# A post-norm transformer layer on eight cores, rewritten around groups of 512 tokens and one list of TensorE work

## The chip, the cores and the metric

The kernel runs on one Trainium2 chip, the same program on each of its eight cores, and each core has one of eight sequences of 2048 tokens with 1024 features. No data goes from core to core. A core has TensorE (matrix products into eight PSUM banks of 128 x 512 float32), VectorE, ScalarE and GpSimd, and DMA queues, of which this kernel uses those of SyncE (SP) and GpSimd (POOL). In the profile the engines are PE, DVE, ACT, POOL and SP. The metric is the time of one execution on the slowest core, in microseconds (us).

## What is computed

The layer is attention inside blocks of 64 tokens, a layer norm without learned scale, a product with the signs of a weight, and a second layer norm:

```python
def _layernorm(x, axis=-1, eps=1e-5):
    m = jnp.mean(x, axis=axis, keepdims=True)
    v = jnp.var(x, axis=axis, keepdims=True)
    return (x - m) / jnp.sqrt(v + eps)
...
        q = (src @ Wq + bq).reshape(B, nb, bs, H, dk)
        k = (src @ Wk + bk).reshape(B, nb, bs, H, dk)
        v = (src @ Wv + bv).reshape(B, nb, bs, H, dk)
        scores = jnp.einsum('bnqhd,bnkhd->bhnqk', q, k) * dk ** (-0.5)
        probs = jax.nn.softmax(scores, axis=-1)
        out = jnp.einsum('bhnqk,bnkhd->bnqhd', probs, v).reshape(B, S, D)
        return out @ Wo + bo
...
        b_weight = jnp.sign(weight)
        return jnp.einsum('bsi,oi->bso', x, b_weight)
...
    x = _layernorm(x + _L0_attn_ref(x, L0_attn_Wq, L0_attn_bq, L0_attn_Wk, L0_attn_bk, L0_attn_Wv, L0_attn_bv, L0_attn_Wo, L0_attn_bo), axis=-1)
    x = _layernorm(x + _L0_ffn_ref(x, L0_ffn_weight), axis=-1)
```

B is 8, S 2048, D 1024, H 8 heads of dk 128 features, bs 64. All tensors are float32 in memory; the kernel's matrix products are in bfloat16.

## The kernel before

**Tiling.** The 2048 tokens of a core are worked off in eight groups of 256, each of two tiles of 128 tokens. Q and K are made with the features on the partitions (`q_fm`, `k_fm`): per 128 features, eight matmuls of 256 columns, one for each 128 rows of the weight (L378, 64 matmuls for Q and 64 for K in a group), and an eviction by ScalarE with the bias (L391). V is made with the tokens on the partitions, 512 columns at a time (L406, eviction L416). Two blocks of 64 tokens share a tile, so the scores of a tile are eight 128x128 matmuls (L448), of which half is of no use; a mask of -30000 is added by two more matmuls of 512 columns (`masku`, `maskv`, L453), and ScalarE takes the exponential of the whole 128x1024 straight from PSUM (L462), without a maximum. VectorE sums (L469), takes the reciprocal (L475) and multiplies (L480); a DMA on SP transposes the result into `probsT` (L488). Then follow PV (L504, evicted by two copies of 512 columns into `ao`, L513) and the output projection (L525), whose bias row, made once from bv, Wo and bo (`boeff`, sums at L436), is a ninth matmul (L530). VectorE adds x (L539) and squares (L554) and makes mean and variance in small operations (L560 to L581); ScalarE has Ln and Exp of the variance (L571), and the norm is written twice, in float32 by VectorE (`ln1`) and in bfloat16 by ScalarE (L591). A DMA transposes the latter into `ln1fm`, which is the stationary operand of the sign product (L614); VectorE adds (L624), the second norm is made in the same way, and the result is stored.

**Loads.** x is loaded on the POOL queue twice per group, in bfloat16 (`x_bf`) and in float32 (`x_tm`); a DMA on SP transposes the first into `x_fm` (L353). Each weight is one load of the whole matrix on the POOL queue, in the order x of group 0, wq, wk, wv, wo, sign weight; a tile is one buffer, so the first matmul of Q waits for all of wq. The sign weight goes through Sign on ScalarE (L328), and its transpose through eight DMAs on SP (L336).

**What sets the order.** Each engine works through a list that the program writes once. `Plan.stage` puts an operation on its engine's list and works out its waits from the buffers that it reads and writes. A wait on another engine is a semaphore. Between two operations of one engine it makes a wait only where the second reads what the first wrote, or writes what it read; two that write different parts of one buffer have none, unless the buffer says `waw`:

```python
        for b in reads:
            need(b.w, selfwait=True)
        for b in writes:
            need(b.w, selfwait=b.waw)
```

Each DMA queue has three semaphores in turn, and a DMA waits until the last one on its semaphore has landed. PSUM is two pools of three banks (`next_bank`) and two banks for the scores (`psc`). In a steady group TensorE's list is: Q and K of the next group, the sign product of the first tile, scores of the next group's first tile, sign product and scores of the second tiles, V of the next group, PV, output projection of both tiles.

## Time and profile before

| | us |
|---|---|
| three runs, slowest core of each | 451.07, 448.61, 447.53 |
| median | 448.61 |
| span of the profiled execution (core 2, the slowest) | 449.3 |
| spans of all eight cores in that execution | 442.0 to 449.3 |
| TensorE busy in the span | 342.2 |
| VectorE, ScalarE, GpSimd busy | 168.3, 137.7, 27.4 |

The profiled execution's own time is its span, 449.3 us, from the first instruction to the last of the slowest core. Busy time is the time in which an engine has an instruction in work; for TensorE that depends on its clock, which the profile gives as a granted clock, 1.00 for the full 2.4 GHz and 0.50 for 1.2 GHz. "Idle before" in a row is the time the engine stood still before the instruction, with what ended it.

### The profile page before, as it was taken

The page shows a single profiled execution, that of the slowest core. Times are in us where ns is not written, and L with a number is a line of the kernel's source. Part 1 is how long each engine was busy: PE and PEld are TensorE (multiplying, and loading weights), DVE is VectorE, ACT ScalarE, POOL GpSimd, SP SyncE. Part 2 cuts the span into 40 slices and gives each one's busy share as a digit, 9 for nine tenths or more (in the row PEclk, how much of TensorE's full clock was granted, in tenths as well). Part 3 has the DMA queues.
Part 4 walks back from the last instruction along what each step waited for, and adds up shares of the span by engine and source line. Part 5 has one row for each costly group of instructions (what it writes and reads, how often), then busy time and mean ns, then how long its engine had stood idle before and what let it go on. Part 6 is the DMA issues. An engine that isn't in the chain of part 4 may idle for free.

```text
span 449.3 us, 6072 instructions; the slowest of 8 cores (442.0 to 449.3 us)
## 1 busy us (share of the span) xinstructions
PE 342.2 (76%) x2128; PEld 198.6 (44%) x2128; DVE 168.3 (37%) x400; ACT 137.7 (31%) x269; POOL 27.4 (6%) x44
## 2 busy tenths in 40 slices
PE   0003918689519999999999999989999999996450
PEld 0002803328304477438545844764386448442110
DVE  5000004131105642744366156327542752464323
ACT  0000602234701425325340723252335317241100
POOL 3001012100000010010001000000100000000000
PEclk9999976998869999999999999999999999998665
DMA  7999969992471482165246413841572431133002
GB/s 96 175 181 180 208 103 127 146 191 95 92 142 23 72 230 53 35 157 139 48 93 143 140 25 70 236 48 23 127 180 47 76 113 36 24 37 117 6 18 94
DMA packets 71168, 46.55 MB, mean 104 GB/s; under 512 B 59847, under 2 KB 59873, under 8 KB 71138
## 3 DMA queue, kind: packets, MB, share of 16 engines
q0 software_dynamic: 11952, 31.47, 31.8%
q1 hardware_dynamic: 59186, 14.70, 20.6%
q8 instruction: 17, 0.28, 0.3%
q14 instruction: 13, 0.11, 0.1%
HBM read 37.77 MB, written 8.39 MB: 103 GB/s over the span
## 4 chain that ended last, share of the span: by engine, by line
PE 58%; DMA 26%; ACT 4%; issue 4%; SPq 3%; DVE 3%; POOL 1%; DVEq 0%; ACTq 0%; POOLq 0%
PE pb L378 19%; PE pb L614 14%; PE pb L525 11%; PE pb L406 8%; DMA wv_sb<-wv 6%; DMA wq_sb<-wq 4%; DMA masku<-mask_scratch 3%; DMA sws_sb<-wf 3%; DMA ln1fm<-ln1bf 3%; SPq L336 2%; PE psc L453 2%; PE pb L530 2%; DMA x_bf<-x 2%; DMA probsT<-probsn 2%; PE psc L448 2%
## 5 line engine op out<-in xcount | busy, mean ns | idle before, releaser
L378 PE MATMUL pb<-x_fm,wq_sb 128*128 128x256 bf16 x512 | 60.2, 281 | 43.3 <-DMA x_fm<-x_bf 43.3
L614 PE MATMUL pb<-swt_sb,ln1fm 128*128 128x512 bf16 x256 | 64.8, 411 | 24.9 <-DMA ln1fm<-ln1bf 14.3
L378 PEld LDWEIGHTS pb<-x_fm,wq_sb 128*128 128x128 bf16 x512 | 50.9, 101 | 52.0 <-issue 44.9
L525 PE MATMUL pb<-wo_sb,ao_sb 128*128 128x512 bf16 x256 | 62.0, 386 | 0.5
L378 PE MATMUL pb<-x_fm,wk_sb 128*128 128x256 bf16 x512 | 59.1, 276 | 3.7 <-ACT k_fm L391 3.7
L406 PE MATMUL pb<-wv_sb,x_fm 128*128 128x512 bf16 x256 | 57.9, 385 | 0.0
L378 PEld LDWEIGHTS pb<-x_fm,wk_sb 128*128 128x128 bf16 x512 | 50.2, 99 | 11.1 <-issue 3.9
L391 ACT ACTIVATE q_fm<-pb,bcol 128x256 bf16<-128x256 f32 x64 | 26.7, 470 | 86.6 <-PE pb L378 86.6
L614 PEld LDWEIGHTS pb<-swt_sb,ln1fm 128*128 128x128 bf16 x256 | 25.8, 104 | 59.8 <-issue 37.3
L624 DVE SCALAR_TENSOR_TENSOR r<-pb,ln 128x512 f32<-128x512 f32 x32 | 21.5, 688 | 79.1 <-PE pb L614 79.1
L469 DVE TENSOR_REDUCE ssum<-probsn 128x8 f32<-128x1024 bf16 x16 | 19.5, 1220 | 76.7 <-ACT probsn L462 76.7
L462 ACT ACTIVATE probsn<-psc 128x1024 bf16<-128x1024 f32 x16 | 16.4, 1024 | 80.9 <-PE psc L453 80.9
L406 PEld LDWEIGHTS pb<-wv_sb,x_fm 128*128 128x128 bf16 x256 | 24.7, 99 | 31.3 <-issue 3.7
L525 PEld LDWEIGHTS pb<-wo_sb,ao_sb 128*128 128x128 bf16 x256 | 22.9, 99 | 30.4 <-issue 8.4
L539 DVE SCALAR_TENSOR_TENSOR r<-pb,x_tm 128x512 f32<-128x512 f32 x32 | 22.0, 689 | 32.8 <-PE pb L530 32.8
L416 ACT CAST v_tm<-pb 128x512 bf16<-128x512 f32 x32 | 18.7, 585 | 34.7 <-PE pb L406 34.7
L391 ACT ACTIVATE k_fm<-pb,bcol 128x256 bf16<-128x256 f32 x64 | 25.1, 470 | 9.9 <-PE pb L378 9.9
L448 PE MATMUL psc<-k_fm,q_fm 128*128 128x128 bf16 x128 | 13.3, 231 | 11.1 <-DMA maskv<-mask_scratch 9.8
L737 POOL DMA_DIRECT2D y<-outb x7 | 5.1, 722 | 269.0 <-DVE r L539 269.0
L480 DVE SCALAR_TENSOR_TENSOR probsn<-probsn,rden 128x1024 bf16<-128x1024 bf16 x16 | 19.6, 1225 | 1.7
L513 ACT CAST ao_sb<-pb 128x512 bf16<-128x512 f32 x32 | 16.8, 604 | 7.4 <-PE pb L504 7.4
L591 ACT ACTIVATE ln1bf<-r,ngm,istd 128x1024 bf16<-128x1024 f32 x14 | 16.6, 1233 | 3.4 <-DVE ngm L581 3.4
(84 smaller groups left out, 204.9 us busy)
## 6 DMA issues: line engine op xcount, KB each, us to landing
x_tm<-x POOLq DMA_DIRECT2D x8, 1024.0 KB, 6.6
y<-outb POOLq DMA_DIRECT2D x7, 1024.0 KB, 5.0
x_bf<-x POOLq DMA_DIRECT2D x8, 512.0 KB, 8.5
wq_sb<-wq POOLq DMA_DIRECT2D x1, 2048.0 KB, 20.0
wk_sb<-wk POOLq DMA_DIRECT2D x1, 2048.0 KB, 32.6
wv_sb<-wv POOLq DMA_DIRECT2D x1, 2048.0 KB, 25.0
wo_sb<-wo POOLq DMA_DIRECT2D x1, 2048.0 KB, 26.6
sws_sb<-wf POOLq DMA_DIRECT2D x8, 256.0 KB, 6.9
```

Of the source, the lines that this page charges most:

```text
L378: last = e.matmul(bank[:, mi * GTOK:(mi + 1) * GTOK], wt[:, kk * D + m * 128: kk * D + (m + 1) * 128], x_fm[:, slot * 2048 + kk * GTOK: sl ...
L391: return e.activation(dst[:, m * GTOK:(m + 1) * GTOK], bank[:, mi * GTOK:(mi + 1) * GTOK], AF.Identity, bias=bcol[:, boff + m:boff + m + 1 ...
L406: last = e.matmul(bank[:, 0:512], x_fm[:, slot * 2048 + kk * GTOK + s * 128: slot * 2048 + kk * GTOK + (s + 1) * 128], wv[:, kk * D + hf * ...
L416: return e.copy(v_tm[:, s * 1024 + hf * 512: s * 1024 + (hf + 1) * 512], bank[:, 0:512])
L448: e.matmul(psc[:, h * 128:(h + 1) * 128], q_fm[:, h * GTOK + s * 128: h * GTOK + (s + 1) * 128], k_fm[:, h * GTOK + s * 128: h * GTOK + (s ...
L469: return e.reduce_sum(ssum[:, s * H:(s + 1) * H], probsn[:, s * 1024:(s + 1) * 1024].rearrange("p (h k) -> p h k", h=H), axis=AX.X)
L480: return e.scalar_tensor_tensor(probsn[:, s * 1024:(s + 1) * 1024], probsn[:, s * 1024:(s + 1) * 1024], 1.0, bass.AP(rden, s * H, [[2 * H, ...
L513: return e.copy(ao[:, s * 1024 + half * 512: s * 1024 + (half + 1) * 512], bank[:, 0:512])
L525: e.matmul(bank[:, 0:512], ao[:, s * 1024 + kk * 128: s * 1024 + (kk + 1) * 128], wo[:, kk * D + hf * 512: kk * D + (hf + 1) * 512], start ...
L539: return e.scalar_tensor_tensor(r1[:, off:off + 512], bank[:, 0:512], 1.0, x_tm[:, slot * 2048 + off: slot * 2048 + off + 512], op0=ALU.mu ...
L614: last = e.matmul(bank[:, 0:512], ln1fm[:, kk * GTOK + s * 128: kk * GTOK + (s + 1) * 128], swt[:, kk * D + hf * 512: kk * D + (hf + 1) * ...
L624: return e.scalar_tensor_tensor(r1[:, off:off + 512], bank[:, 0:512], 1.0, ln1[:, off:off + 512], op0=ALU.mult, op1=ALU.add, accum_out=rsu ...
```

## The change

The kernel is written anew; what it computes stays the same.

- **Layout from the host.** x comes a second time, transposed and by groups of 512 tokens (`xp`), the sign weight transposed (`wft`), and the biases of Q, K and V as columns (`bc`). The DMA transposes of x and of the sign weight are gone.
- **Groups of 512 tokens.** There are four; Q and K are 512 columns to a matmul.
- **Start.** The first group's Q, K and V run with the 128 rows of a weight as the outer loop and all eight PSUM banks as accumulators (`qk_stream`, `v_stream`), so each matmul waits for one slice of the weight and one of x. The slices are loaded in that order on the POOL queue, with eight semaphores. The banks are then evicted by ScalarE and VectorE in turn.
- **One list of work.** The remaining 72 pieces of Q, K and V (eight matmuls of 512 columns and one eviction each) are "units" that `fill(n)` puts between the other work. After the start the kernel goes through 16 tiles of 128 tokens; in turn `it` stand the scores and the first half of the softmax of tile it+1, one unit, PV of tile it, the second half of the softmax of it+1, the sign product and second norm of tile it-2, the output projection and first norm of tile it, and `quota` - 1 further units (four in turns 0 to 10, one later).
- **Softmax.** No mask. Per bank and per block of 64 tokens VectorE takes the maximum over the block's own 64 keys and subtracts it (eight operations on 64 partitions x 256 elements), ScalarE takes the exponential of 128x512, VectorE sums, takes the reciprocal and multiplies into the two diagonal blocks of `pn`, whose other parts are zero from the start.
- **Biases.** That of V is added where PV is evicted, in eight activations of 128 columns (one per head) in place of two copies of 512; that of the projection is added to the residual by GpSimd ahead of time (`add_bo`).
- **First norm.** Only the mean is subtracted (`cbf`, and `ngm1` in the following sum); the scale drops out in the second norm, whose epsilon is multiplied by variance + epsilon (`e1`). Mean and variance come from BN_STATS and BN_AGGR on VectorE.
- **Sign weight.** Eight chunks in float32 on the SP queue, by way of two staging slots (`stg`), each with a Sign on ScalarE; they stand in the lists of SP and ScalarE behind the second half of the softmax of tile 0.
- **Waits.** `Plan.stage` now makes a wait for every dependence between two operations of one engine, except on TensorE. Two writes of different parts of one buffer count as a dependence.

TensorE's list in a steady stretch. Before, from the sign product of a group's second tile to the projection of the next group's first (L614 sign product, L448 and L453 scores and mask, L406 V, L504 PV, L525 and L530 projection and bias row):

```order
L614 MATMUL pb<-swt_sb,ln1fm 128x512 x16
L448 MATMUL psc<-k_fm,q_fm 128x128 x4
L453 MATMUL psc<-maskv,masku 128x512
L448 MATMUL psc<-k_fm,q_fm 128x128 x4
L453 MATMUL psc<-maskv,masku 128x512
L406 MATMUL pb<-wv_sb,x_fm 128x512 x32
L504 MATMUL pb<-probsT,v_tm 128x128 x16
L525 MATMUL pb<-wo_sb,ao_sb 128x512 x8
L530 MATMUL pb<-boeff,ones_bf 128x512
```

After, from the scores of one tile to the units behind the projection of the tile before it (L307 scores, L235 units of Q and K, L370 PV, L441 sign product, L394 projection):

```order
L307 MATMUL pb<-k_fm,q_fm 128x128 x8
L235 MATMUL pb<-x_fm,wq_sb 128x512 x8
L370 MATMUL pb<-pT,v_tm 128x128 x8
L441 MATMUL pb<-swt,cfm 128x512 x16
L394 MATMUL pb<-wo_sb,ao 128x512 x16
L235 MATMUL pb<-x_fm,wk_sb 128x512 x32
```

Before, V of a whole group (32 matmuls) stood between the scores and PV, and PV of two tiles ahead of their projections; now one unit stands between the scores of a tile and PV of the tile before it, the sign product of another tile between PV and the projection, and four units behind the projection.

ScalarE's list around PV, with the semaphores that each operation waits for. Before (two exponentials, V, PV evictions, second norm):

```order
L462 ACTIVATE probsn<-psc 128x1024 [waits sem_pe,sem_sp3]
L462 ACTIVATE probsn<-psc 128x1024 [waits sem_pe,sem_sp]
L416 CAST v_tm<-pb 128x512 [waits sem_pe] x4
L513 CAST ao_sb<-pb 128x512 [waits sem_pe] x4
L713 ACTIVATE lnv<-varr,epsc 128x2 [waits sem_dve]
L717 ACTIVATE istd<-lnv 128x2 [waits sem_act]
```

After (L336 exponential, L271 a unit's eviction, L379 PV evictions, L461 to L471 second norm, L422 centring):

```order
L336 ACTIVATE pex<-sms 128x512 [waits sem_dve]
L271 CAST v_tm<-pb 128x512 [waits sem_pe]
L379 ACTIVATE ao<-pb,bcol 128x128 [waits sem_pe]
L379 ACTIVATE ao<-pb,bcol 128x128 [waits sem_act] x3
L379 ACTIVATE ao<-pb,bcol 128x128 [waits sem_act,sem_pe]
L379 ACTIVATE ao<-pb,bcol 128x128 [waits sem_act] x3
L461 ACTIVATE lnv<-mv,e 128x1 [waits sem_dve]
L464 ACTIVATE rstd<-lnv 128x1 [waits sem_act]
L471 ACTIVATE xr<-xr,nmr,rstd 128x1024 [waits sem_act,sem_dve]
L422 ACTIVATE cbf<-xr,ngm 128x1024 [waits sem_dve,sem_sp7]
```

In place of two copies per tile that wait for TensorE alone there are eight activations, of which seven wait for the one before them on ScalarE itself (`sem_act`); ahead of them stand the exponential of the next tile, which waits for VectorE, and a unit's eviction.

ScalarE's list where the sign weight is made. Before (L416 and L513 evictions of V and PV of group 0, L328 Signs, L391 evictions of Q of group 1):

```order
L513 CAST ao_sb<-pb 128x512 [waits sem_pe] x4
L328 ACTIVATE sws_sb<-sws_sb 128x1024 [waits sem_gp]
L328 ACTIVATE sws_sb<-sws_sb 128x1024 [waits sem_gp2]
L328 ACTIVATE sws_sb<-sws_sb 128x1024 [waits sem_gp3]
L328 ACTIVATE sws_sb<-sws_sb 128x1024 [waits sem_gp]
L391 ACTIVATE q_fm<-pb,bcol 128x256 [waits sem_pe]
```

After (L201 Signs; L223 evictions of units, L336 exponential of tile 1, L379 PV of tile 0):

```order
L201 ACTIVATE swt<-stg 128x1024 [waits sem_sp3]
L201 ACTIVATE swt<-stg 128x1024 [waits sem_sp4]
L201 ACTIVATE swt<-stg 128x1024 [waits sem_sp5]
L201 ACTIVATE swt<-stg 128x1024 [waits sem_sp6]
L201 ACTIVATE swt<-stg 128x1024 [waits sem_sp7]
L201 ACTIVATE swt<-stg 128x1024 [waits sem_sp0]
L201 ACTIVATE swt<-stg 128x1024 [waits sem_sp1]
L201 ACTIVATE swt<-stg 128x1024 [waits sem_sp2]
L223 ACTIVATE q_fm<-pb,bcol 128x512 [waits sem_act,sem_pe] x4
L336 ACTIVATE pex<-sms 128x512 [waits sem_dve]
L223 ACTIVATE k_fm<-pb,bcol 128x512 [waits sem_pe]
L379 ACTIVATE ao<-pb,bcol 128x128 [waits sem_pe]
```

The Signs stood in two lots behind the PV evictions of group 0; now all eight stand ahead of them, and ahead of four evictions and the exponential of tile 1, each with a wait for its own load on SP.

The diff, cut to its core (`...` marks what is left out; lines of before are given for `Plan.stage` and the main loop alone):

```diff
-        def need(tag, selfwait=False):
+        def need(tag):
             if tag is None:
                 return
-            e2, v = tag
-            if e2 == sem:
-                if selfwait and eng in ("act", "dve") and v > self.flushed[eng]:
-                    waits[eng] = max(waits.get(eng, 0), v)
-                    self.flushed[eng] = v
+            s2, v = tag
+            if s2 == "pe" and eng == "pe":
                 return
...
+            if self.floor[eng].get(s2, 0) < v:
+                waits[s2] = max(waits.get(s2, 0), v)
...
         for b in reads:
-            need(b.w, selfwait=True)
+            need(b.w)
         for b in writes:
-            need(b.w, selfwait=b.waw)
-            for e2, v in b.readers.items():
-                need((e2, v), selfwait=True)
...
+            need(b.w)
+            for tag in b.readers.items():
+                need(tag)
...
+        def load_wf(k):
+            s = k % NSTG
+            P.stage("sp", lambda e: e.dma_start(
+                stg[:, s * D:(s + 1) * D], w_h["wft"][k * 128:(k + 1) * 128, :]),
+                writes=[Bstg[s]])
+            P.stage("act", lambda e: e.activation(
+                swt[:, k * D:(k + 1) * D], stg[:, s * D:(s + 1) * D], AF.Sign),
+                reads=[Bstg[s]], writes=[Bswt[k]])
+
...
+            if eng == "act":
+                P.stage("act", lambda e: e.activation(
+                    dst[:, off:off + GTOK], pb[i][:, :], AF.Identity,
+                    bias=bcol[:, bo + m:bo + m + 1], scale=1.0),
...
+        def qk_stream(n, g):
+            for k in range(NK):
+                for m in range(8):
+                    P.stage("pe", lambda e, k=k, m=m: qk_mm(e, n, g, m, k, m),
+                            reads=[Bw[n][k], Bxfm[g % 2][k]], writes=[Bpb[m]])
+            for m in range(8):
+                qk_evict(n, g, m, m, "dve" if m % 2 else "act")
...
+            P.stage("pe", mm, reads=[Bq[g], Bk[g]], writes=[Bpb[SB[0]], Bpb[SB[1]]])
...
+        def softmax_a(t):
+            for hb in range(2):
+                for b in range(2):
+                    r = slice(b * BS, (b + 1) * BS)
+                    src = pb[SB[hb]][r, :].rearrange(
+                        "p (h k) -> p h k", h=4)[:, :, b * BS:(b + 1) * BS]
+                    P.stage("dve", lambda e, r=r, hb=hb, src=src: e.reduce_max(
+                        smx[r, hb * 4:(hb + 1) * 4], src, axis=AX.X),
+                        reads=[Bpb[SB[hb]]], writes=[Bmx])
...
+                    P.stage("dve", lambda e, r=r, hb=hb, src=src: e.tensor_tensor(
+                        sms[r, hb * 256:(hb + 1) * 256].rearrange(
+                            "p (h k) -> p h k", h=4), src,
+                        smx[r, hb * 4:(hb + 1) * 4].unsqueeze(2).broadcast_to([BS, 4, BS]),
+                        ALU.subtract),
+                        reads=[Bpb[SB[hb]], Bmx], writes=[Bsms])
+            P.stage("act", lambda e: e.activation(
+                pex[:, :], sms[:, :], AF.Exp, scale=SCALE),
+                reads=[Bsms], writes=[Bpex])
+
+        def softmax_b(t):
+            s = t % 2
+            P.stage("dve", lambda e: e.reduce_sum(
+                ssum[:, :], pex[:, :].rearrange("p (h k) -> p h k", h=H), axis=AX.X),
+                reads=[Bpex], writes=[Bssum])
+            P.stage("dve", lambda e: e.reciprocal(rden[:, :], ssum[:, :]),
...
+            for b in range(2):
+                r = slice(b * BS, (b + 1) * BS)
+                P.stage("dve", lambda e, r=r, b=b: e.tensor_tensor(
+                    pn[r, s * D:(s + 1) * D].rearrange(
+                        "p (h k) -> p h k", h=H)[:, :, b * BS:(b + 1) * BS],
+                    pex[r, :].rearrange("p (h k) -> p h k", h=H),
+                    rden[r, :].unsqueeze(2).broadcast_to([BS, H, BS]), ALU.mult),
+                    reads=[Bpex, Brden], writes=[Bpn[s]])
...
+                P.stage("pe", mm, reads=[Bv[t % NV], BpT[s]], writes=[Bpb[i]])
+                for hh in range(4):
+                    h = half * 4 + hh
+                    P.stage("act", lambda e, h=h, hh=hh, i=i: e.activation(
+                        ao[:, s * D + h * 128: s * D + (h + 1) * 128],
+                        pb[i][:, hh * 128:(hh + 1) * 128], AF.Identity,
+                        bias=bcol[:, 2 * NK + h:2 * NK + h + 1], scale=1.0),
+                        reads=[Bpb[i], Bbc], writes=[Bao[s]])
...
+                P.stage("pe", mm, reads=[Bao[s]] + Bw["wo"], writes=[Bpb[i]])
+                o = xs * D + hf * 512
+                P.stage("dve", lambda e, o=o, i=i: e.tensor_tensor(
+                    xr[:, o:o + 512], pb[i][:, :], xr[:, o:o + 512], ALU.add),
+                    reads=[Bpb[i], Bxr[xs]], writes=[Bxr[xs]])
+                P.stage("dve", lambda e, o=o, hf=hf: e.bn_stats(
+                    st[:, hf * 6:(hf + 1) * 6], xr[:, o:o + 512]),
+                    reads=[Bxr[xs]], writes=[Bst[0]])
...
+            P.stage("act", lambda e: e.activation(
+                cbf[:, s * D:(s + 1) * D], xr[:, xs * D:(xs + 1) * D],
+                AF.Identity, bias=ngm1[:, f:f + 1], scale=1.0),
+                reads=[Bxr[xs], Bng1[f]], writes=[Bcbf[s]])
+            c = t % 3
+            P.stage("sp", lambda e: e.dma_start(
+                cfm[:, c * D:(c + 1) * D].rearrange("p (c f) -> p c f", c=8),
+                cbf[:, s * D:(s + 1) * D].rearrange("p (c f) -> p c f", c=8),
+                transpose=True), reads=[Bcbf[s]], writes=[Bcfm[c]])
...
+                xr[:, o:o + 512], xr[:, o:o + 512], ngm1[:, f:f + 1], pb[i][:, :],
+                op0=ALU.add, op1=ALU.add),
+                reads=[Bpb[i], Bxr[xs], Bng1[f]], writes=[Bxr[xs]])
+            P.stage("dve", lambda e: e.bn_stats(
+                st[:, 12 + hf * 6:12 + (hf + 1) * 6], xr[:, o:o + 512]),
...
+                xr[:, xs * D:(xs + 1) * D], xr[:, xs * D:(xs + 1) * D],
+                AF.Identity, bias=nmr[:, :], scale=rstd[:, :]),
+                reads=[Bxr[xs], Bnmr, Brstd], writes=[Bxr[xs]])
+            P.stage("sp", lambda e: e.dma_start(
+                y_h[t * TOK:(t + 1) * TOK, :], xr[:, xs * D:(xs + 1) * D]),
+                reads=[Bxr[xs]])
...
-        emit_xfm(0)
-        emit_qk(0, 0)
-        emit_qk(0, 1)
-        emit_scores_s(0, 0)
...
-            emit_loads(g + 1)
-            emit_xfm(g + 1)
-            emit_v(g)
...
-            emit_oproj(g)
-            if g == 0:
-                emit_sws_sign(0, 4)
...
+        for k in range(NK):
+            load_x(0, k, k + 1)
+            load_w("wq", k)
+        for k in range(NK):
+            load_w("wk", k)
+        for k in range(NK):
+            load_w("wv", k)
+        load_x(1, 0, 4)
+        load_x(1, 4, 8)
+        for k in range(NK):
+            load_w("wo", k)
...
+        qk_stream("wq", 0)
+        qk_stream("wk", 0)
+        v_stream(0)
+        load_x(2, 0, 8)
+        load_xr(0)
+        load_xr(1)
+        scores(0)
+        softmax_a(0)
...
+        fill(1)
+        softmax_b(0)
+        fill(3)
+        for k in range(NK):
+            load_wf(k)
+        add_bo(0)
+        fill(4)
+        quota = [5] * 11 + [2] * 5
+        for it in range(NT):
+            if it + 2 < NT:
+                load_xr(it + 2)
+            if it + 1 < NT:
+                add_bo(it + 1)
...
+                scores(it + 1)
+                softmax_a(it + 1)
+            n = quota[it]
+            fill(1)
...
+            pv(it)
+            if it + 1 < NT:
+                softmax_b(it + 1)
+            if it >= 2:
+                ffn(it - 2, 0)
+                ffn(it - 2, 1)
+                ln2(it - 2)
+            else:
+                fill(1)
+            oproj(it)
+            ln1(it)
+            fill(n - 1)
+        for t in (NT - 2, NT - 1):
+            ffn(t, 0)
+            ffn(t, 1)
+            ln2(t)
...
+    xp = np.ascontiguousarray(
+        x.reshape(8, NG, GTOK, NK, 128).transpose(0, 1, 4, 3, 2))
```

## Rows read from the trace of the kernel before

**Rows 1.** The page, busy time, share of the span and instructions of each engine.

```profile
PE 342.2 (76%) x2128; PEld 198.6 (44%) x2128; DVE 168.3 (37%) x400; ACT 137.7 (31%) x269; POOL 27.4 (6%) x44
```

**Rows 2.** Windows by stage: length, busy time of each engine, clock, DMA share.

```profile
core 2: us, PE busy (x) PEld busy (x) DVE busy (x) ACT busy (x) POOL busy (x), PEclk, DMA share, GB/s
0.00:41.40 41.40, 0.01 (x1) 0.04 (x2) 6.25 (x36) 0.00 (x0) 5.86 (x11) 1.00 1.01 158
41.40:161.40 120.00, 88.07 (x513) 50.02 (x514) 28.65 (x58) 37.94 (x67) 9.63 (x16) 0.86 0.73 126
161.40:404.80 243.40, 237.19 (x1567) 142.78 (x1566) 117.94 (x260) 95.26 (x192) 10.16 (x15) 1.00 0.41 92
404.80:449.30 44.50, 16.95 (x51) 5.74 (x50) 15.44 (x46) 4.47 (x10) 1.71 (x3) 0.67 0.18 59
```

**Rows 3.** Chain of waits, one steady pass: start, us, what.

```profile
202.42 14.13 PE pb L378 x128
...
225.94 7.03 PE pb L406 x32
...
233.98 0.66 PE pb L504 x8
...
243.40 14.13 PE pb L378 x128
```

**Rows 4.** Groups by line and shape: busy us, mean ns; idle before, releaser.

```profile
L391 ACT ACTIVATE k_fm<-pb,bcol 128x256 bf16<-128x256 f32 x64 | 25.1, 470 | 9.9 <-PE pb L378 9.9
...
L469 DVE TENSOR_REDUCE ssum<-probsn 128x8 f32<-128x1024 bf16 x16 | 19.5, 1220 | 76.7 <-ACT probsn L462 76.7
L416 ACT CAST v_tm<-pb 128x512 bf16<-128x512 f32 x32 | 18.7, 585 | 34.7 <-PE pb L406 34.7
...
L591 ACT ACTIVATE ln1bf<-r,ngm,istd 128x1024 bf16<-128x1024 f32 x14 | 16.6, 1233 | 3.4 <-DVE ngm L581 3.4
L462 ACT ACTIVATE probsn<-psc 128x1024 bf16<-128x1024 f32 x16 | 16.4, 1024 | 80.9 <-PE psc L453 80.9
...
L328 ACT ACTIVATE sws_sb<-sws_sb 128x1024 bf16<-128x1024 bf16 x8 | 7.8, 1055 | 0.0
...
L571 ACT ACTIVATE lnv<-varr,epsc 128x2 f32<-128x2 f32 x7 | 2.0, 292 | 0.0
...
L436 DVE TENSOR_TENSOR boeff<-pb,bo_row 1x512 bf16<-1x512 f32 x2 | 1.4, 679 | 6.7 <-PE pb L427 6.7
```

**Rows 5.** Timeline of VectorE, two dependent small operations: start, us, instruction.

```profile
205.62 0.16 DVE L560 TENSOR_TENSOR msum<-rsum 128x2 f32<-128x2 f32 x1
205.89 0.16 DVE L564 TENSOR_TENSOR msq<-msum 128x2 f32<-128x2 f32 x1
```

**Rows 6.** Timeline of TensorE after two idle times, and SP's transposes before the first.

```profile
73.04 5.56 SPq L488 DMA_TRANSPOSE probsT<-probsn  x2
...
88.48 1.01 PE L504 MATMUL pb<-probsT,v_tm 128*128 128x128 bf16 x8 [3.84 <-DMA probsT<-probsn]
89.29 3.16 PE L525 MATMUL pb<-wo_sb,ao_sb 128*128 128x512 bf16 x8
...
92.70 1.90 PE L525 MATMUL pb<-wo_sb,ao_sb 128*128 128x512 bf16 x8
...
300.19 3.61 PE L614 MATMUL pb<-swt_sb,ln1fm 128*128 128x512 bf16 x16 [1.66 <-DMA ln1fm<-ln1bf]
```

**Rows 7.** Window behind the idle time of 3.84 us, columns as in rows 2.

```profile
88.50:91.50 3.00, 3.00 (x14) 1.60 (x15) 0.00 (x0) 2.34 (x4) 0.71 (x1) 0.50 1.07 281
```

**Rows 8.** Chain of waits, its first load and its tail.

```profile
2.79 20.01 DMA wq_sb<-wq
...
410.42 3.07 DMA ln1fm<-ln1bf
413.62 6.53 PE pb L614 x16
...
439.63 3.35 DMA y<-outb
```

1012 lines of the change are left out of this document (306 added, 706 removed).

## The prediction

> **What bounds the kernel now.** I read the busy shares first, then the stages, then the chain of waits inside one stage, and last the durations of single instructions. TensorE leads with 342.2 us of 449.3 [rows 1], but that is a mean over unlike stages. Cut in four [rows 2], it is: 41.4 us in which TensorE has one instruction and the DMA engines are full; 120.0 us in which it is busy 88.1 and its clock is at 0.86; 243.4 us of steady passes, 97% busy at full clock; and 44.5 us of tail with 17.0 busy at 0.67. One steady pass of 256 tokens goes from 202.42 to 243.40, so 41.0 us, or 20.5 per 128 tokens [rows 3], and in the chain of waits it is TensorE nearly throughout. So there are about 170 us outside the steady passes in which TensorE does little, and that is where a redesign can win; inside them it can win only what leaves TensorE, and lose what makes TensorE wait.
>
> **What leaves TensorE.** A matmul of 512 columns costs 0.22 us in a row of its like (32 in 7.03) [rows 3], and 128 of 256 columns cost the same 14.13 as 64 of 512 would. Per 256 tokens the mask (4 matmuls of 512 columns) and the bias row of the output projection (4) go: 8 x 0.22, or 1.8 us, 14 in all. The transposes of x and of the sign weights leave the DMA queues too, as those arrive transposed from the host. The work left per 128 tokens is scores 0.65 (taken from the like 8 matmuls of PV, 0.66), PV 0.66, feed-forward 3.52, output projection 3.52, and 5 filler units of 8 matmuls, 8.8: 17.15 us a pass, if nothing waits.
>
> **What a pass waits for.** The order on TensorE is scores(t+1), one unit, PV(t), feed-forward(t-2), output projection(t), four units. The projection needs all of `ao`, which ScalarE evicts, and ScalarE takes exp(t+1) before these evictions, and exp needs eight VectorE operations behind the new scores. I walk one pass from the start of its scores, at 0.
> VectorE: 512 elements take 0.68 and 1024 take 1.22 [rows 4], so 1.06 ns an element, and 256 take 0.41. All eight write `smx` or `sms`, so each waits for the one before; such a dependent step starts 0.10 after the end of the last (205.62 + 0.16 to 205.89) [rows 5]. Eight cost 8 x 0.51 = 4.1, from 0.75 to 4.85.
> The Trainium skill, page "VectorE: DVE Perf Modes", section "The DRAIN you can't avoid", says that a semaphore after each operation costs nothing extra. The trace shows the 0.10 [rows 5]; by the page the pass would be 0.8 shorter and the total about 10 us less.
> ScalarE: exp over 512, hand-over 0.10 and 0.585 (like L416), ends at 5.55. The unit's eviction of Q or K with a bias of 512 columns: 0.470 for 256 (L391) and 256 more at 0.86 ns (L416 against L462), 0.69, ends at 6.25. Eight evictions of 128 columns with a bias lie between 0.292 (2 columns, L571) and 0.470 (256): 0.38 each. Each writes `ao` and so waits for the one before, 0.10 (in the order before, L513 waits for TensorE alone): 8 x 0.48 = 3.84, until 10.1. With a hand-over, the projection starts at 10.2.
> TensorE is through with feed-forward at 0.65 + 1.76 + 0.66 + 3.52 = 6.6. **So it waits 3.6 us in each pass**, for work that ended long before in the old order. Projection and four units, 48 x 0.22 = 10.56, end the pass at 20.8.
> The clock adds to it. After an idle time of 3.84 us the granted clock stood at 0.50 (1.2 GHz), and eight PV matmuls took 1.01 against 0.66 and eight of the projection 3.16 against 1.90: 1.6 lost [rows 6, 7]. After 1.66 us of idle time 16 matmuls took 3.61, and nothing was lost [rows 6]. The wait here, 3.6, is nearest to the first: I take 1.5, with bounds 0 and 1.6. **A pass is 22.3 us**, longer than the 20.5 of now, though it holds less work, since passes 0 to 10 also do the Q, K and V of later groups. What SP carries is covered: the transpose of `pn` is queued about 8.2 into a pass, lands some 3 to 4 later (3.07) [rows 8] and is wanted at the next PV, at 24.7; `cfm` is wanted two passes later; without this cover a transpose would cost its 3 us in each pass.
>
> **The head.** All weights came in one after the other before; wq landed at 22.8 (2.79 + 20.01) [rows 8] with half a group of x, 2.6 MB written. The Q stream needs 3.15 MB: 27 us at that rate, 22 at the 158 GB/s of [rows 2], and I take 27. It starts with the first slices instead of at 41.4. K and V are then bound by TensorE: 64 matmuls, 14.1, and a changeover. Eight banks are evicted by ScalarE and VectorE in turn, and each eviction writes the one `Bq` or `Bk`, so they form a chain, 4 x 0.79 + 4 x 0.78 = 6.3; 1.5 of it lie in the end of the stream and 1.8 in the row of matmuls that it delays, so 3 us each. V ends at 27 + 2 x 17.1 = 61 (57 to 66 by the other load rate and a clock loss at each changeover).
> Scores(0) wait 2 for banks 6 and 7. Maximum, difference and exp take 5.5, sum, reciprocal and two products 2.6, so `pn` is ready at 71, and its transpose is queued. Behind it on SP stand the loads of the sign weights, of two staging slots, each of which is freed by a Sign on ScalarE. The transpose meets wo, x and residual rows still loading; two such transposes, issued from 73.04, landed at 88.4 under such load [rows 6], so it lands between 75 and 83: 79. A round of two slots is a 0.5 MB transfer like the last store, 3.35 [rows 8], a Sign of 1.06 (L328) and hand-overs of 0.3: 4.7, and four of them end at 98 if they start when the transpose lands, at 92 if the first loads land with it. I take 96. All this time ScalarE stands in front of a Sign, and behind it in its queue are four evictions, exp(1) and the evictions of PV(0); TensorE runs out of banks at about 80 (its eight units and scores(1) are done by then, and the second half of PV(0) needs the bank of unit 5). After the Signs: 4 x 0.79, exp 0.6, a unit 0.7, PV 3.84, so the first projection starts at 104.4, and pass 1 at 104.4 + 10.56 + 1.5 = 116.5. POOL's loads and its bias additions run ahead of their use and have six residual slots; I cost them at nothing, and a bias addition that were late would hold the projection's first VectorE operation.
>
> **The end.** Passes 1 to 10: 10 x 22.3, to 339.5. From pass 11 on there are two units each, and VectorE's own chain is longer than TensorE's: 4.1 + 0.8 (exp) + 2.6 + 3.1 (feed-forward: two sums and two statistics of 512, bounded by L436 as no row has BN_STATS) + 0.3 + 0.8 (Ln 0.29, Exp taken alike, hand-overs) + 0.3 + 3.1 (projection) + 0.8, and 0.9 in which it waits for the projection: 16.8; three of them to 389.9. From the scores of pass 14: its projection ends at 16; ScalarE evicts PV(15) only behind the centring of tile 14, so the last projection runs from 23.1 to 28.3 at a partly lowered clock; statistics 2.2, centring 1.25 (L591), transpose 3.07, feed-forward 6.5 at half clock [rows 8], statistics and second norm 4.3, store 3.35, 0.7 around it: 50 (16 + 7.1 + 5.2 + 2.2 + 1.25 + 3.07 + 6.5 + 4.3 + 3.35 + 0.7). **The sum is 440** against the profiled span of 449.3; the median of the runs, 448.61, is the same within 0.2%, so I leave it there.
>
> **The rivals.** (A) TensorE doesn't wait, or keeps its clock. If the clock stays up, 11 passes gain 1.5 and the tail 3: 420. If the evictions pass without the 0.10 and the small operations are nearer to 0.3, the wait is gone and a pass is 17.2; ten of them gain 51, and the first pass and the tail the 4 of a clock that stays: 385. For it speaks that short gaps in the steady passes cost no clock; against it that every step of the chain has its row. Chance 0.20.
> (B) Slower: the chain to the projection is longer than I priced. No row shows a VectorE operation on 64 partitions of strided PSUM, nor a ScalarE eviction that waits for its neighbour. From 0.7 us more per pass, 13 passes, it is no faster than before; with 0.6 for each of the 16 steps it is 1.7 more, so 462. For it speaks that ScalarE and VectorE both carry more, smaller instructions than now; chance 0.23.
> (C) The head doesn't stream: slices of x with rows of 2 KB, as no row shows, may load at half the speed of rows of 4 KB, and the transpose and the sign weights come later by the same 8 to 12 us: 450. Chance 0.05; it mostly adds to B.
>
> **How the numbers follow.** My forecast, 440, has 0.52, with its own range 428 to 452. What a measurement of this kernel can tell from no change is about 1%, 444 to 453. Of the forecast 0.30 lies below, 0.19 within, 0.03 above. With A, faster is 0.50; with a little of B and C, within 1% is 0.23; slower is 0.27. The range leaves out the empty end of A and the far end of B: 412 to 466.
>
> **What would show it.** The steady passes should be 21 to 23.5 us from scores to scores, with TensorE waiting 3 to 4 us before each first projection matmul, put down to ScalarE's `ao`, and a granted clock below 1.00 right behind. The first matmul should stand before 10 us, V end at about 61, and a gap of more than 10 us lie before the first projection, with ScalarE waiting for `stg`. I am wrong if the passes are at 17 to 18, if the chain of waits names VectorE's statistics in the first eleven, or if the Signs are over by 85.

## The result, and the profile after

The changed kernel takes 463.27 us (median of 4 runs, 462.25 to 463.70) against 449.17 us of the kernel before in the same comparison. The ratio is 1.0295, 95% interval 1.0235 to 1.0354; it goes by the fast runs alone, since one of the four fell into the slower of the chip's two states, and the plain medians give 1.031. The kernel is 3% slower, where 2% faster was forecast. The profiled execution has a span of 461.5 us on core 4.

The page, busy time of each engine, answers to [rows 1]:

```profile
PE 335.0 (73%) x1506; PEld 147.5 (32%) x1536; DVE 203.4 (44%) x413; ACT 161.6 (35%) x301; POOL 70.1 (15%) x80
```

VectorE and ScalarE have become busier by 35 and 24 us, GpSimd by 43; TensorE is busy for about as long as before, though it has less work. The windows by stage, columns as in [rows 2]: the first Q, K and V; from there to the scores at the start of turn 1; turns 1 to 10; turns 11 to 13; the rest.

```profile
0.00:76.20 76.20, 52.59 (x189) 20.26 (x192) 8.52 (x11) 8.29 (x13) 22.54 (x46) 0.89 0.95 145
76.20:138.20 62.00, 33.32 (x150) 14.90 (x154) 16.20 (x34) 22.40 (x34) 12.51 (x10) 0.78 0.51 140
138.20:357.90 219.70, 180.84 (x855) 82.06 (x872) 117.56 (x244) 92.54 (x178) 29.73 (x21) 0.90 0.29 75
357.90:407.30 49.40, 38.31 (x191) 17.60 (x193) 34.74 (x71) 20.88 (x44) 5.28 (x3) 0.90 0.26 60
407.30:461.50 54.20, 29.97 (x126) 12.63 (x127) 26.38 (x55) 17.52 (x34) 0.00 (x0) 0.78 0.23 68
```

TensorE starts at 11.6 us instead of 41.4, but of the 138 us up to turn 1 it is idle for 52. A turn takes 22.0 us (219.7 by 10), its clock at 0.90 in the mean, where [rows 2, 3] had 20.5 us for 128 tokens at 1.00. One turn in the timeline (start, length, engine, line, operation, count, and in brackets the idle time before with its releaser):

```profile
204.32 0.61 PE L307 MATMUL pb<-k_fm,q_fm 128*128 128x128 bf16 x8
205.04 2.00 DVE L322 TENSOR_REDUCE smx<-pb 64x4 f32<-64x256 f32 x4 [5.23 <-PE pb L307]
206.94 3.62 PE L441 MATMUL pb<-swt,cfm 128*128 128x512 bf16 x16
207.14 2.00 DVE L330 TENSOR_TENSOR sms<-pb,smx 64x256 f32<-64x256 f32 x4
209.23 0.63 ACT L336 ACTIVATE pex<-sms 128x512 bf16<-128x512 f32 x1 [3.96 <-DVE sms L330]
209.77 0.67 ACT L223 ACTIVATE q_fm<-pb,bcol 128x512 bf16<-128x512 f32 x1
210.34 3.63 ACT L379 ACTIVATE ao<-pb,bcol 128x128 bf16<-128x128 f32 x8
214.12 6.23 PE L394 MATMUL pb<-wo_sb,ao 128*128 128x512 bf16 x16 [3.56 <-ACT ao L379]
```

The chain reads from top to bottom: scores, four maxima, four differences, exponential, a unit's eviction, eight PV evictions, and only then the projection, for which TensorE has been free 3.56 us. Its 16 matmuls then take 6.23 us in place of the 3.62 of the 16 above them: the granted clock of this stretch (the last but two of the columns of [rows 2]) is 0.57, so most of it ran at 1.2 GHz.

```profile
214.12:220.36 6.24, 6.24 (x17) 2.26 (x18) 3.25 (x7) 1.74 (x3) 0.00 (x0) 0.57 0.34 95
```

At the start, the timeline shows three things: Q's last row ends at 34.55, each of K and V waits for evictions before it runs freely, and TensorE stands still for 22.2 us while SP loads the sign weight.

```profile
32.66 1.89 PE L235 MATMUL pb<-x_fm,wq_sb 128*128 128x512 bf16 x8 [1.69 <-DMA wq_sb<-wq]
33.18 1.28 ACT L223 ACT_TABLE_LOAD   x1 [33.18 <-PE pb L235]
41.59 14.31 PE L235 MATMUL pb<-x_fm,wk_sb 128*128 128x512 bf16 x56 [0.34 <-DVE q_fm L228]
61.54 14.57 PE L263 MATMUL pb<-wv_sb,x_fm 128*128 128x512 bf16 x56 [0.34 <-DVE k_fm L228]
...
87.78 23.48 SPq L198 DMA_DIRECT2D stg<-wft  x8
...
117.09 0.59 PE L370 MATMUL pb<-pT,v_tm 128*128 128x128 bf16 x4 [22.20 <-ACT q_fm L223]
125.07 1.86 PE L394 MATMUL pb<-wo_sb,ao 128*128 128x512 bf16 x4 [4.02 <-ACT k_fm L223]
```

### The profile page after: what moved, and what is told of

It reads as the page before. It is cut to its first block, busy times and chain, and to the rows that moved or that the text cites. A ratio compares the mean times of both kernels' runs of the same rounds, so it can differ in the third digit from the quotient of the medians.

```text
span 461.5 us, 5288 instructions; the slowest of 8 cores (453.1 to 461.5 us)
## 1 busy us (share of the span) xinstructions
PE 335.0 (73%) x1506; PEld 147.5 (32%) x1536; DVE 203.4 (44%) x413; ACT 161.6 (35%) x301; POOL 70.1 (15%) x80
## 4 chain that ended last, share of the span: by engine, by line
PE 43%; DVE 17%; ACT 15%; DMA 11%; issue 9%; POOL 1%; DVEq 1%; ACTq 1%; SPq 0%; POOLq 0%
PE pb L394 18%; PE pb L235 14%; ACT ao L379 9%; PE pb L263 8%; DMA wq_sb<-wq 6%; DVE sms L330 6%; DVE smx L322 6%; DMA stg<-wft 5%; ACT q_fm L223 2%; PE pb L441 1%; PE pb L307 1%; ACT k_fm L223 1%; DVE st L405 1%; DVE xr L402 1%; ACT swt L201 1%
## 5 line engine op out<-in xcount | busy, mean ns | idle before, releaser
L394 PE MATMUL pb<-wo_sb,ao 128*128 128x512 bf16 x252 | 85.1, 509 | 61.1 <-ACT ao L379 53.1
L235 PE MATMUL pb<-x_fm,wq_sb 128*128 128x512 bf16 x249 | 60.0, 394 | 17.3 <-DMA wq_sb<-wq 16.9
L394 PEld LDWEIGHTS pb<-wo_sb,ao 128*128 128x128 bf16 x256 | 30.5, 124 | 115.6 <-issue 105.6
L235 PE MATMUL pb<-x_fm,wk_sb 128*128 128x512 bf16 x252 | 61.7, 396 | 4.2 <-ACT q_fm L223 2.3
L441 PE MATMUL pb<-swt,cfm 128*128 128x512 bf16 x247 | 59.4, 392 | 4.0 <-DMA cfm<-cbf 3.4
L322 DVE TENSOR_REDUCE smx<-pb 64x4 f32<-64x256 f32 x64 | 27.0, 422 | 69.4 <-PE pb L307 64.0
L379 ACT ACTIVATE ao<-pb,bcol 128x128 bf16<-128x128 f32 x128 | 47.0, 367 | 11.3
L213 POOL TENSOR_TENSOR xr<-xr,bo_b 128x1024 f32<-128x1024 f32 x16 | 37.7, 2355 | 22.2 <-DMA xr<-x 22.0
L422 ACT ACTIVATE cbf<-xr,ngm 128x1024 bf16<-128x1024 f32 x16 | 18.4, 1148 | 64.6 <-DVE e L418 64.6
L235 PEld LDWEIGHTS pb<-x_fm,wq_sb 128*128 128x128 bf16 x256 | 25.4, 101 | 48.7 <-issue 22.5
L235 PEld LDWEIGHTS pb<-x_fm,wk_sb 128*128 128x128 bf16 x256 | 25.4, 100 | 37.4 <-issue 11.2
L441 PEld LDWEIGHTS pb<-swt,cfm 128*128 128x128 bf16 x256 | 25.1, 101 | 32.6 <-issue 7.6
L336 ACT ACTIVATE pex<-sms 128x512 bf16<-128x512 f32 x16 | 10.1, 629 | 58.4 <-DVE sms L330 58.4
L330 DVE TENSOR_TENSOR sms<-pb,smx 64x256 f32<-64x256 f32 x64 | 27.0, 422 | 7.0 <-DVE smx L322 0.5
L223 ACT ACTIVATE k_fm<-pb,bcol 128x512 bf16<-128x512 f32 x28 | 19.1, 681 | 24.3 <-PE pb L235 20.0
L448 DVE SCALAR_TENSOR_TENSOR xr<-xr,ngm,pb 128x512 f32<-128x512 f32 x32 | 23.9, 747 | 8.1 <-PE pb L441 5.3
L370 PE MATMUL pb<-pT,v_tm 128*128 128x128 bf16 x128 | 10.1, 222 | 22.2 <-ACT q_fm L223 22.2
```

What stands on the lines that cost most here:

```text
L213: P.stage("pool", lambda e: e.tensor_tensor(xr[:, s * D:(s + 1) * D], xr[:, s * D:(s + 1) * D], bo_b[:, :], ALU.add), reads=[Bxr[s], Bbo], ...
L223: P.stage("act", lambda e: e.activation(dst[:, off:off + GTOK], pb[i][:, :], AF.Identity, bias=bcol[:, bo + m:bo + m + 1], scale=1.0), rea ...
L235: return e.matmul(pb[i][:, :], w_sb[n][:, k * D + m * 128: k * D + (m + 1) * 128], x_fm[:, off:off + GTOK], start=(k == 0), stop=(k == NK ...
L322: P.stage("dve", lambda e, r=r, hb=hb, src=src: e.reduce_max(smx[r, hb * 4:(hb + 1) * 4], src, axis=AX.X), reads=[Bpb[SB[hb]]], writes=[Bmx])
L330: P.stage("dve", lambda e, r=r, hb=hb, src=src: e.tensor_tensor(sms[r, hb * 256:(hb + 1) * 256].rearrange("p (h k) -> p h k", h=4), src, s ...
L379: P.stage("act", lambda e, h=h, hh=hh, i=i: e.activation(ao[:, s * D + h * 128: s * D + (h + 1) * 128], pb[i][:, hh * 128:(hh + 1) * 128], ...
```

## The experiments

Where no interval stands, a kernel ran once, beside the kernel before on the same chip; the time of that one is given with it (448.1 is a median of seven, the others are single runs). The changed kernel's own 463.3 us is from the comparison above. The kernel before took 448.1 to 452.1 us in these comparisons, so a difference of less than some 4 us between two of them says little.

**The turn: waits between neighbours.** The first kernel gives each maximum, each difference and each PV eviction a buffer of its own in `Plan.stage`; the order stays.

```diff
-        Bmx, Bsms, Bpex, Bssum, Brden = (Buf() for _ in range(5))
+        Bmx = [Buf() for _ in range(4)]
+        Bsms = [Buf() for _ in range(4)]
...
-        Bao = [Buf() for _ in range(2)]
+        Bao = [[Buf() for _ in range(H)] for _ in range(2)]
```

> The four maxima, the four differences and the eight PV evictions of a tile write buffers of their own, so the waits between neighbours of one engine go; the order stays. Theory S (the added waits between neighbours make the chain long): 0.09 us for each of 15 steps, 1.4 us of the 3.5 us wait go, a turn is 20.0 to 20.6 us and the time 440 to 445 us. Rival (VectorE and ScalarE need the 0.09 us between any two operations, with or without a semaphore): the chain keeps its 8 x 0.53 and 8 x 0.45 us, a turn stays at 22.0 and the time at 463 us.

Measured: 422.8 us (before: 452.1). A turn is 18.14 us (145.11 us from the scores at 156.76 to those at 301.87, eight turns). The same rows as above, in its timeline, and a window over the eight turns:

```profile
211.91 1.78 DVE L324 TENSOR_REDUCE smx<-pb 64x4 f32<-64x256 f32 x4 [2.69 <-PE pb L309]
213.72 1.78 DVE L332 TENSOR_TENSOR sms<-pb,smx 64x256 f32<-64x256 f32 x4
216.70 2.16 ACT L381 ACTIVATE ao<-pb,bcol 128x128 bf16<-128x128 f32 x8
219.00 3.61 PE L396 MATMUL pb<-wo_sb,ao 128*128 128x512 bf16 x16 [1.58 <-ACT ao L381]
...
156.76:301.87 145.11, 131.92 (x691) 62.92 (x704) 98.45 (x200) 67.08 (x143) 25.00 (x19) 1.00 0.40 93
```

The eight evictions take 2.16 us instead of 3.63, the VectorE steps 1.78 instead of 2.00 for four. The rival falls, and theory S was too small: 2.0 us of the wait went, and with only 1.5 to 1.8 left the projection's 16 matmuls take 3.61 us and the granted clock is 1.00, so the clock's loss went too.

In the trace an eviction of 128 columns takes 0.388 us in the mean, and one starts every 0.25 without waits; with a wait on the one before it one starts every 0.46 (0.367 long). So each wait costs 0.2 us: the gap of 0.09 that it opens and the overlap of a little over 0.1 that it closes. The Trainium skill, page "ScalarE: Activation LUTs", section "What ACT_TABLE_LOAD costs", says that activations back to back overlap by some 93 ns and that one with a bias column takes 280 ns and 0.833 ns per column, an estimate of 0.39 us here. The trace agrees with the length; the overlap is 0.11 to 0.16 us here.

On VectorE four operations differ by 0.22 us, 0.07 for each of three waits. The Trainium skill, page "VectorE: DVE Perf Modes", section "The DRAIN you can't avoid", says that a semaphore after each VectorE operation costs nothing extra, as measured on eight `tensor_copy`. By that, taking the waits away would save nothing, so the 0.8 us a pass that the prediction drew from the page do not follow from it; for these operations the measurement decides for 0.07 us each.

The PV evictions alone:

> Only the eight PV evictions write buffers of their own; the waits between the softmax's maxima and differences stay. If the waits on ScalarE are what counted (3.63 us for eight with waits, 2.16 without): TensorE's wait falls from 3.5 to 2.0 us and the clock holds for part of the projection, a turn is 18.6 to 19.8 us, the time 428 to 440 us. If those on VectorE count as much: a turn above 20.5 us, the time above 445 us.

Measured: 437.9 us (before: 448.1), a turn of 20.4 us.

```profile
200.17 2.17 ACT L379 ACTIVATE ao<-pb,bcol 128x128 bf16<-128x128 f32 x8
202.48 5.30 PE L394 MATMUL pb<-wo_sb,ao 128*128 128x512 bf16 x16 [2.09 <-ACT ao L379]
...
202.48:207.78 5.30, 5.30 (x17) 2.06 (x18) 3.93 (x7) 1.12 (x3) 0.00 (x0) 0.68 0.25 49
```

The wait fell by 1.5 us as expected, but the clock still dropped behind 2.0 to 2.5 us of wait, in all of turns 2 to 11 (0.68 in the stretch shown), and cost 1.7 us (5.30 against 3.61); the turn came out longer than expected, and the time within the expected band. So of the 40 us that the waits cost, some 25 went with ScalarE's alone, and 15 more with VectorE's once ScalarE's were gone. VectorE's alone were not taken away, so what they would bring by themselves is not shown.

**The turn: the order.** The exponential is staged behind the PV evictions.

```diff
 def softmax_a(t):
-            P.stage("act", lambda e: e.activation(
-                pex[:, :], sms[:, :], AF.Exp, scale=SCALE),
...
 def softmax_b(t):
+            P.stage("act", lambda e: e.activation(
+                pex[:, :], sms[:, :], AF.Exp, scale=SCALE),
```

> ScalarE's exponential of the next tile stands behind the PV evictions instead of ahead of them; nothing else moves. Theory O (order): TensorE's wait of 3.5 us ahead of each projection comes from the chain scores, eight VectorE operations, exponential that stands ahead of the evictions; then the evictions start some 2.9 us into a turn and end at about 6.6, the wait falls below 0.7 and a turn from 22.0 to 17.3 to 18.7 us, the time from 463 to 415 to 425 us. Theory W (work): the eight evictions of 3.6 us are themselves the wait; then 2 us or more of it stay and a turn is above 20 us, the time above 440 us.

Measured: 447.8 us (before: 452.1), two turns of 17.1 us at first, then 18.6 to 24.1 us, with waits of 0.5 to 2.6 us ahead of the projection and, in six turns, of 0.5 to 2.7 inside PV. Neither theory holds as put: the time is theory W's, and the wait does not come from the eight evictions by themselves. The timeline of a later turn shows where ScalarE stands:

```profile
219.59 0.62 ACT L339 ACTIVATE pex<-sms 128x512 bf16<-128x512 f32 x1
220.31 0.69 DVE L342 TENSOR_REDUCE ssum<-pex 128x8 f32<-128x512 bf16 x1 [4.65 <-ACT pex L339]
...
227.68 1.24 ACT L471 ACTIVATE xr<-xr,nmr,rstd 128x1024 f32<-128x1024 f32 x1 [0.43 <-DVE nmr L467]
...
231.47 1.15 ACT L422 ACTIVATE cbf<-xr,ngm 128x1024 bf16<-128x1024 f32 x1 [2.55 <-DVE e L418]
232.52 0.67 ACT L223 ACTIVATE k_fm<-pb,bcol 128x512 bf16<-128x512 f32 x1
...
236.34 3.66 ACT L379 ACTIVATE ao<-pb,bcol 128x128 bf16<-128x128 f32 x8
239.89 0.62 ACT L339 ACTIVATE pex<-sms 128x512 bf16<-128x512 f32 x1
```

The unit evictions and the PV evictions now stand behind the centring (`cbf`), which waits for VectorE's sums, and these stand behind the sums of the softmax, which wait for the exponential of the turn before (219.59): a loop through both engines, 20.3 us from one exponential to the next (239.89). The next kernel cuts it, with the centring staged behind the PV evictions of the next turn:

```diff
             pv(it)
+            if it > 0:
+                centre(it - 1)
             if it + 1 < NT:
```

> The changed kernel with the exponential behind the PV evictions (as in the first experiment) and, in addition, the centring of a tile behind the PV evictions of the next turn instead of ahead of that turn's units. Theory L (with the exponential moved, a turn became a loop: exponential, second half of the softmax, feed-forward sums, second norm, projection sums, centring, unit evictions, PV evictions, exponential, some 20 us around): with the centring taken out of it the loop is cut, TensorE's wait ahead of the projection falls below 0.7 us, a turn is 17.1 to 18.0 us and the time 405 to 420 us. Rival (the eight PV evictions of 3.6 us remain the wait): a turn stays above 19.5 us and the time above 438 us.

Measured: 412.1 us (before: 448.1); ten turns from 133.92 to 310.37 take 17.6 us each, the wait is 0.5 to 1.4 us in turns 2 to 10, and all 15 projections behind the first have 3.61 us.

```profile
227.84 3.61 PE L394 MATMUL pb<-wo_sb,ao 128*128 128x512 bf16 x16 [1.05 <-ACT ao L379]
```

Theory L holds for the turn and the time, though the wait stays above its 0.7 us in five of these nine turns. With it holds theory O in this form: the eight evictions, still 3.6 us long, hide for the most part when they stand early enough.

**The turn: the maximum.**

```diff
-                    P.stage("dve", lambda e, r=r, hb=hb, src=src: e.reduce_max(
...
-            P.stage("act", lambda e: e.activation(
-                pex[:, :], sms[:, :], AF.Exp, scale=SCALE),
+                    P.stage("act", lambda e, r=r, hb=hb, src=src: e.activation(
+                        pex[r, hb * 256:(hb + 1) * 256].rearrange(
+                            "p (h k) -> p h k", h=4), src, AF.Exp, scale=SCALE),
```

> The changed kernel without the maximum and the difference: ScalarE takes the exponential of the four diagonal pieces (64 partitions x 256) straight from PSUM; the rest stays, the waits between neighbours too. Theory: the eight VectorE operations are over half of the chain ahead of the evictions; four exponentials of 0.47 us and waits between them take 2.6 us in place of 4.2 + 0.6, so 1.2 to 1.6 us of the 3.5 us wait stay, the clock no longer falls, a turn is 18.2 to 18.8 us, the last turns lose VectorE's 4.2 us each, and the time is 400 to 412 us. Rival (ScalarE is the next bound, since it takes over work): a turn stays above 20 us and the time above 430 us.

Measured: 410.1 us (before: 450.9). A turn is 17.4 us (153.75 to 310.12, nine turns), the wait 0.6 to 1.1 us, and every projection in it has its 3.6 us.

```profile
212.84 3.61 PE L381 MATMUL pb<-wo_sb,ao 128*128 128x512 bf16 x16 [0.93 <-ACT ao L366]
```

The rival falls; the time lies in the theory's band, and the turn below it, since the four exponentials took 1.8 us instead of the 2.6 that I gave them. Three different cuts into one chain thus each bring 40 to 53 us. They don't add up in full, since each takes most of the same wait and clock loss: behind the cut waits, the maximum brought 26 us more (below).

**The start: Signs.** The sign weight is loaded behind wo on GpSimd's queue and cast on the way; the Signs stand between units.

```diff
-            P.stage("sp", lambda e: e.dma_start(
-                stg[:, s * D:(s + 1) * D], w_h["wft"][k * 128:(k + 1) * 128, :]),
+            P.stage("gp", lambda e: e.dma_start(
+                swt[:, k * D:(k + 1) * D], w_h["wft"][k * 128:(k + 1) * 128, :]),
...
-            fill(n - 1)
+            for r in range(n - 1):
+                fill(1)
+                if it < 2:
+                    sign_wf(it * 4 + r)
```

> The sign weight is loaded on GpSimd's queue behind wo, cast to bfloat16 in place of the staging slots, and the Signs stand one by one behind the units of turns 0 and 1. Theory H1 (the 22.2 us in which TensorE has nothing at 94.9 are ScalarE standing in front of Signs whose loads come two at a time): the gap falls below 5 us, the first projection starts near 108 us instead of 125, the time falls by 15 to 20 us, to 443 to 448. Rival H1b (the head is bound by the bytes to be loaded, and the wait moves to the exponential, PV or wo): the first projection starts after 117 us, less than 8 us gained.

Measured: 443.4 us (before: 452.1); the first projection starts at 103.60, 21.5 us earlier, and the gap is 3.72 us, now put down to the transpose of the probabilities. H1 holds.

```profile
98.29 1.01 PE L369 MATMUL pb<-pT,v_tm 128*128 128x128 bf16 x8 [3.72 <-DMA pT<-pn]
...
103.60 5.31 PE L393 MATMUL pb<-wo_sb,ao 128*128 128x512 bf16 x16 [0.89 <-ACT k_fm L222]
```

**The start: evictions.**

```diff
-        Bq = [Buf() for _ in range(2)]
-        Bk = [Buf() for _ in range(2)]
-        Bv = [Buf() for _ in range(NV)]
+        Bq = [[Buf() for _ in range(H)] for _ in range(2)]
+        Bk = [[Buf() for _ in range(H)] for _ in range(2)]
+        Bv = [[Buf() for _ in range(2)] for _ in range(NV)]
```

> Each eviction of Q, K and V writes a buffer of its own, so that ScalarE's and VectorE's evictions at the ends of the first Q, K and V run side by side. Theory H2 (each changeover is a chain of eight evictions through one buffer, 6.2 us from the first to the last of the first eight K matmuls): the first eight K and V matmuls take 3.0 to 3.5 us, V ends at 69 to 71 us instead of 76, and the time falls by 5 to 8 us, to 455 to 458, if the Signs then follow earlier too. Rival H2b (the slices of wk and wv aren't there earlier): V ends after 74 us, the time stays at 461 or above.

Measured: 457.9 us (before: 452.1), as H2 expected. K and V now run without a break:

```profile
30.32 1.89 PE L235 MATMUL pb<-x_fm,wq_sb 128*128 128x512 bf16 x8 [0.98 <-DMA wq_sb<-wq]
33.10 14.28 PE L235 MATMUL pb<-x_fm,wk_sb 128*128 128x512 bf16 x64 [0.89 <-ACT q_fm L223]
47.22 14.31 PE L263 MATMUL pb<-wv_sb,x_fm 128*128 128x512 bf16 x64
...
110.81 0.58 PE L370 MATMUL pb<-pT,v_tm 128*128 128x128 bf16 x4 [24.31 <-ACT q_fm L223]
```

V ends at 61.5, earlier than expected, because the clock holds as well: 64 matmuls take 14.3 us, where 56 took as long before. Of the 14.6 us, 2.3 lie ahead of K, as Q ended at 32.2 on this core. Of all these only 7.0 reach the first projection (118.03): the gap in front of the Signs grows to 24.3.

**The start: what Q waits for.** wk is loaded only when wq has landed, and bo's broadcast moves behind wo.

```diff
-                writes=[Bw[n][k]])
+                reads=Bw["wq"] if n == "wk" else [], writes=[Bw[n][k]])
```

> The changed kernel with the loads of wk issued only when all slices of wq have landed, and the broadcast of bo behind wo, so that in the first stream nothing but x and wq is loaded. Theory F (4.8 MB were moved in the first 35 us, 1.7 MB of it not Q's: slices of wk in flight and bo): the last slice of wq lands at 23 to 27 us and Q ends at 25 to 29 us instead of 34.5; K then waits some 3 us for its first slice. Rival C of the prediction (slices of x and wq load at a lower rate than whole tiles): Q ends at 31 us or later although it is alone. The whole time says little here, 455 to 463 us by either.

Measured: 462.8 us (before: 449.5). The last slice of wq landed at 29.3 and Q ended at 31.3: between the two. Of the 7.5 us by which the changed kernel's Q ended later than the forecast 27, 2.0 are the last row of matmuls, which I had left out, and 2.3 the rate: alone, 3.15 MB took until 29.3, 107 GB/s and not the 115 of my reckoning (2.6 MB by 22.8). The other 3.2 can't all be put down to the other loads. On the eight cores of the changed kernel Q ended between 30.3 and 34.5 (median 33.4), and on those of this run between 30.1 and 32.5 (median 31.2); in the nine other runs here with the same first loads the medians lie between 31.8 and 35.1. So the other loads cost about 2 us, hardly clear of that spread, and the rest is that the slowest core's Q was a late one. Why the first slice lets TensorE start only at 9 to 12 us in every run here, with four loads in flight as with eight, stays open.

**Together.** First the three kernels with own buffers and the moved Signs in one, then that one without the maximum, then that one with four loads in flight on GpSimd's queue, bo behind wo, the function table loaded early and eight more units ahead of the first PV:

> Own buffers for softmax pieces, PV and Q, K, V evictions, and the sign weight on GpSimd's queue with the Signs spread over turns 0 and 1. If the gains add up (40 for the waits of a turn, 20 for the Signs, 7 for the evictions at the start): 393 to 402 us. Rival: the gains of the head overlap, since the first transpose of the probabilities then waits behind loads that are in flight (it landed 14 us after its issue where V ended at 62 us): the first projection starts after 95 us and the time is 402 to 412 us.

> The former without the maximum and the difference (four exponentials of 64 partitions x 256 into buffers of their own). The 1.5 us wait that is left in a turn goes: a turn is 17.1 to 17.4 us, and the last four turns, where VectorE is the bound, fall by 3 to 4 us each: 15 to 25 us less than the run with the maximum. Rival (ScalarE's list becomes the wait): less than 8 us less.

> The former with four loads in flight on GpSimd's queue in place of eight, the broadcast of bo behind wo, ScalarE's function table loaded ahead of the first eviction, and eight more units ahead of the first PV (four in place of five per turn in most turns). Theory H3 (a load or transpose takes as long as the bytes in flight ahead of it): Q's first slice lands at 6 to 7 us instead of 11, Q ends at 27 to 30 us, the transpose lands within 8 us, and the time falls by 8 to 15 us. Rival (four in flight don't fill the DMA engines): Q ends later than 32 us and the time falls by less than 5 us.

Measured: 406.9, 380.5 and 381.6 us (before: 450.9). In the first the rival holds: the transpose issued at 72.4 behind the loads landed at 104.6, and TensorE waited for it.

```profile
104.74 1.01 PE L371 MATMUL pb<-pT,v_tm 128*128 128x128 bf16 x8 [23.58 <-DMA pT<-pn]
```

The second is 26.4 us faster than the first, where 15 to 25 were expected. In it TensorE never waits in turns 5 to 9: 16.43 us each (203.72 to 220.15 to 236.59). The third gained at the start and lost it again: in the turns of four units waits of 0.3 to 1.0 us came back, and the last turns waited 1.5 to 4.9 us for the exponential, which stands behind the centring; H3 falls for the loads, as Q's first slice landed at 10.9 and Q ended at 33.5. For the transpose it holds in part: it landed 12.0 us behind its issue (68.5 to 80.6), not within 8, but with eight loads in flight the second run's had taken 24.1 (69.4 to 93.5). The last kernel has eight loads in flight, four units in most turns, the Signs between the eight units ahead of the first PV, and the centring behind the next turn's PV evictions:

```diff
-        quota = [5] * 11 + [2] * 5
+        for k in range(NK):
+            fill(1)
+            sign_wf(k)
+        quota = [4, 4, 4, 4, 4, 4, 4, 4, 4, 5, 5] + [2] * 5
```

> The run without the maximum (380.5 us), with eight loads in flight, bo's broadcast behind wo, eight more units ahead of the first PV with the Signs between them, four units in most turns, and the centring behind the next turn's PV evictions. If the 12.6 us wait for the first transpose is covered by units and the loop of the last turns is cut: 10 us at the start and 6 to 10 us at the end less, 360 to 368 us. Rival (the units moved ahead are missed later, and the chain of softmax, sums and norms sets the shorter turns): 374 us or more.

Measured: 347.1 us (346.4 to 347.5, 4 runs), 0.773 of before (95% interval 0.769 to 0.777), better than expected; what each of its changes against the 380.5 us brought was not run by itself. Its windows (up to turn 1, turns 1 to 10, the rest):

```profile
0.00:111.90 111.90, 91.78 (x400) 39.49 (x401) 17.65 (x28) 34.34 (x58) 36.94 (x63) 0.95 0.92 151
111.90:263.80 151.90, 149.32 (x810) 72.17 (x809) 83.86 (x164) 89.65 (x201) 32.66 (x23) 1.00 0.43 112
263.80:345.90 82.10, 62.25 (x328) 29.21 (x328) 49.62 (x93) 39.07 (x91) 5.29 (x3) 0.89 0.31 84
```

In the middle TensorE is busy for 98%, and the transpose of the first tile, though it took 25 us, is covered. It leaves out the maximum, as the kernel before did, and keeps the streamed start, the one list and the folded first norm.

## Why the prediction was wrong

Its steps against the trace, in the order of the sum:

| step | forecast | measured | difference |
|---|---|---|---|
| Q ends | 27 | 34.5 | +7.5 |
| K and V | 34 | 41.6 | +7.6 |
| V's end to the last Sign | 35 | 40.3 | +5.3 |
| from there to turn 1 | 20.5 | 21.8 | +1.3 |
| turns 1 to 10 | 223 | 219.7 | -3.3 |
| turns 11 to 13 | 50.4 | 49.3 | -1.1 |
| the rest | 50 | 54.2 | +4.2 |
| sum | 440 | 461.5 | +21.5 |

**What held.** The turn: the wait was put at 3.6 us, in front of the projection, for ScalarE's `ao`, and is 3.5 to 3.9 in turns 2 to 10; the eight VectorE steps took 4.10 us (4.1 forecast) and the eight evictions 3.63 (3.84), and the clock took 1.85 us of a turn (5.46 us a projection in the mean of turns 2 to 11, against 3.61) where 1.5 stood. The late turns are 16.5 us (16.8). SP's transposes cost nothing in a turn, as said.

**What failed is the head**, the part that began with "Q end 27": three terms of it were too small, 20.4 us together, nearly the whole miss.

The Q stream was priced at a rate that earlier loads had reached (115 GB/s, and 107 even alone) and without its last row of matmuls; some 2 us are the loads beside it, and the slowest core's Q was late among the eight.

A changeover was put at 3 us, a chain of 6.3 of which 1.5 hide in the end of the stream. The two chains took some 7.0 each, the function table load of 1.28 us at the beginning of the first took its cover, and beside the row of matmuls that they delay the two changeovers cost 5.3 and 3.9. The larger part, 4.2 us, is the clock, which the sum had at full speed and only the range (57 to 66) allowed for: 56 matmuls took 14.31 and 14.57 us instead of 12.3. The windows that hold the two streams:

```profile
34.60:56.60 22.00, 18.09 (x65) 6.91 (x66) 3.75 (x5) 3.66 (x6) 7.21 (x15) 0.84 1.07 168
56.60:76.20 19.60, 16.91 (x62) 6.58 (x62) 3.01 (x5) 3.22 (x7) 2.09 (x4) 0.83 0.81 132
```

With buffers of their own the evictions cost 0.9 us and the clock held (V at 61.5, the 61 of the forecast, for another reason).

The rounds of the sign weight took 28.6 us for four, 7.2 each and not 4.7. A round of two staging slots was priced as one transfer of 0.5 MB, like the last store before; but each slot's load is 512 KB, so a round moves two:

```profile
y<-outb POOLq DMA_DIRECT2D x2, 512.0 KB, 3.1
stg<-wft SPq DMA_DIRECT2D x8, 512.0 KB, 5.4
```

From Sign to Sign the rounds took 8.1, 8.5, 6.4 and 5.6 us. Beside the first two residual rows were loading, beside the last two nothing (the last slice of wo had landed at 75.5, ahead of them all). It is luck that this term missed by 5.3 us only and not by 9.8: the loads did not wait for the transpose and began 11.7 us behind V's end, where the sum has them begin 16.2 behind it. That the Signs block ScalarE was forecast; the run with the Signs spread shows it by taking them away.

The 4.2 us at the end are a smaller miss. The last projection ran from 23.0 to 28.3 us behind the scores that open turn 14 (407.28), as forecast, and the last store landed at 455.9; but the span ends 5.6 us behind that, where the sum had 0.7 for everything around it and the kernel before took 1.9 (447.4 to 449.3).

**The rivals.** B gave 462, but its mechanism did not happen: no step of the chain was longer than priced by more than 0.05 us. That its number is near the measured one is a coincidence with the head's miss. Of A, the clock stayed up only once part of the wait had gone (a turn of 18.1 without the waits between neighbours); a turn near its 17.2 came with the order changed (17.6) or the maximum gone (17.4, and 16.4 without the waits too), not with cheaper steps. C is at most a small part: the slices loaded at 107 instead of 115 GB/s, far from half.

**Where the gain of the redesign went.** TensorE starts 30 us earlier, and the matmuls need 16.4 us a turn; but in each turn 3.6 us of waiting and 1.85 of lowered clock make it longer than the old 20.5 us per 128 tokens, and the Signs cost 22 us once. What costs is neither the groups of 512 nor the one list but what makes TensorE wait: a rule that counts two writes of different parts of one buffer as a dependence, two orders on ScalarE (the exponential ahead of the PV evictions, all Signs in a row), and the maximum ahead of the exponential.

## What to carry to other kernels

Where an engine's operations fill parts of one tile, give each part its own entry in the planner: on ScalarE a wait between neighbours cost twice its gap (0.2 us against 0.09), because it also took the overlap of the two. Follow an in-order list around the whole turn, since an operation that waits holds up everything behind it, and moving it can close a loop through another engine. Price a transpose by the loads in flight beside it (3.0 us alone, 12 with four, 24 to 32 with eight here), a round of loads by all the bytes that it moves, and a wait of TensorE by the clock behind it as well.

## What was unexpected of the hardware

- ScalarE: eight activations of 128x128 with a bias take 2.16 us without waits and 3.63 with a wait on the one before; each is 0.37 to 0.39 long in the mean of either.
- TensorE's clock: with a wait of 1.5 to 1.8 us in each turn 16 matmuls took 3.61 us in every steady turn, with 2.0 to 2.5 us 5.30 in turns 2 to 11 of the run with the PV evictions alone, while a wait of 3.16 in its turn 12 was followed by 3.61; in the run with the moved exponential a wait of 2.32 was followed by 5.30 in one turn and by 3.61 in another. What decides between them is open.
- A DMA transpose that takes 3.04 us in the tail landed 32 us behind its issue where eight weight loads were in flight, and 12 us where four were.
